# Second expert layer with W2 as the weights over both batches, its result turned back in blocks of 128 slots, and first fills on a cleared buffer

## The chip, the cores and the metric

One core of a Trainium2 chip runs the whole program as one launch. The time is the device time of an execution in microseconds (us). "Span" is the time from the first to the last instruction of the profiled execution.

## What is computed

A decoder of two layers over x of shape (2, 512, 128), batch 2. Layer 0: gated linear attention, cross attention over 77 context rows with 16 heads, and a mixture of 8 experts whose every expert runs on all tokens. Layer 1: a causal attention, cross attention again, and a mixture of 8 experts with a capacity: each batch's tokens go to their two best experts, an expert takes at most 80 tokens of a batch (its slots), and later ones are dropped. Each part is added to x. The change touches the last part, and the first few microseconds of the program:

```python
x = x + _L0_attn_ref(_layernorm(x), ...)          # gated linear attention
...
x = x + _L1_ffn_ref(_layernorm(x), Wr, W1, b1, W2, b2)

def _L1_ffn_ref(x, Wr, W1, b1, W2, b2):            # K = 2, capacity = 80, 8 experts, hidden 512
    probs = jax.nn.softmax(x @ Wr, axis=-1)
    topk_probs, topk_experts = jax.lax.top_k(probs, K)
    ...
    buf = buf.at[e_flat, b_idx, pos_c].add(x_rep * keep[..., None])
    h = jax.nn.relu(jnp.einsum('ebnc,ech->ebnh', buf, W1) + b1[:, None, None, :])
    y = jnp.einsum('ebnh,ehc->ebnc', h, W2) + b2[:, None, None, :]
    y_tok = y[e_flat, b_idx, pos_c] * keep[..., None] * p_flat[..., None]
    return y_tok.reshape(B, T, K, C).sum(axis=2)
```

## The kernel before

Every engine has an instruction stream of its own, in an order written out by hand; semaphores (the names in `s.`) join them. x stays in the on-chip buffer as eight tiles of 128 tokens (`X`), four for each batch. TensorE's results go to eight banks of 512 columns (`bank[0]` to `bank[7]`).

The start. SyncE's queue loads batch 0 of x, a block of early weights with the identity matrix (`early_sb`), batch 1 of x, masks, and a block of all later small weights (`work_sb`, in which the biases `b2` stand repeated on all 128 partitions, 1024 columns). GpSimd's queue loads `half_sb`, the constants in 16 bits. VectorE makes the statistics of a batch and normalises it (`ln_moments`, `ln_norm`, lines 596 to 620), ScalarE makes the reciprocal deviation between them (`ln_rstd`), TensorE turns the four tiles into `bank[7]` (`ln`, line 992) and ScalarE moves the turned batch to `nT` (`ln_out`). TensorE first waits for `half_sb` and runs `FILL_START` = 7 fills, matmuls of 512 columns on constants whose result nobody reads (`warm`, line 987):

```python
pe.wait_ge(s.half_in, 16)
warm(FILL_START, bank[6])
pe.wait_ge(s.early_in, 16)
ln(LN_X, 0)
```

After them come the projections of batch 0 and then of batch 1. ScalarE's order at the start is: deviation and `nT` of batch 0, deviation of batch 1, two sigmoids of batch 0's gate product, one of its query product, `nT` of batch 1, and so on.

The end. `disp` holds for each token tile, expert and slot a 1 where the token sits (VectorE), `wdisp` the same times the token's weight for the expert (GpSimd). TensorE's `dispatch` gathers the tokens into slots; ScalarE moves them to `xd` (128 features by expert, batch, slot). Then a loop of rounds `e` runs over the experts, with the second layer one round behind the first and the combine one round behind that. In a round TensorE does (lines 1389 to 1425):

- the first layer of expert e: four matmuls, W1's chunk of 128 hidden units as weights, the 160 slots of both batches as the moving side, into `bank[2]` and `bank[3]`. VectorE adds b1, cuts at zero and writes `h1` (two buffers);
- for each batch, four turns of `wdisp` (128 tokens by the 80 slots of expert e) into `bank[b]`, which ScalarE copies to `dpT` (80 partitions by 512 tokens);
- the second layer of expert e-1, batch by batch: four matmuls with the 80 slots of `h1` as weights and W2's chunk of 128 columns as the moving side, into `bank[4 + b]`: the result is already slots by features. VectorE adds b2 and writes `y1` (80 partitions, two buffers);
- the combine of expert e-2, batch by batch: four matmuls, `dpT` (80 slots by 128 tokens) as weights and `y1` as the moving side, summed over the experts in `bank[6 + b]`.

After the last round VectorE adds `bank[6 + b]` to x, batch by batch, and SyncE stores it.

Of the kernel before, what the change touches and what calls it, by code (L numbers as in the profile page):

```python
# [8 lines left out]
ALU = mybir.AluOpType  # L9
ACT = mybir.ActivationFunctionType  # L10
# [3 lines left out]
BF16 = mybir.dt.bfloat16  # L14
# [4 lines left out]
B, S, D = 2, 512, 128  # L19
P = 128  # L20
TPB = S // P
# [15 lines left out]
CAP = int(S / E1 * 1.25)  # L37
LEVELS = 8
# [29 lines left out]
def columns(*parts):  # L68
# [17 lines left out]
    ("bo0", D), ("bo1", D), ("abv", D), ("br0", E0), ("b2", E1 * D),  # L86
# [6 lines left out]
FILL_START = 7  # L93
# [3 lines left out]
def program(nc, x, early, glamask, work, half, padmask, keymask, keyrows, ffn0, ffn1, out):  # L97
    ctx = ExitStack()
    with ctx:
        def sb(name, shape, dt=F32):  # L100
            return ctx.enter_context(nc.sbuf_tensor(name, shape, dt))
# [13 lines left out]
        tiny = sb("tiny", [P, 1])  # L115

        def wk(name, lo=0, n=None):
            at, size = WORK[name]
            return work_sb[:, at + lo:at + (size if n is None else lo + n)]
# [19 lines left out]
        dpT = region_a[0:CAP, 0:B * E1 * S].rearrange("p (b e t) -> p b e t", b=B, e=E1)  # L139
# [61 lines left out]
        region_d, offset_d = arena("region_d", nx + nh + 2 * B * D)  # L201
        xd = region_d[:, 0:nx].rearrange("p (e b c) -> p e b c", e=E1, b=B)
        h1 = region_d[:, nx:nx + nh].rearrange("p (i c n) -> p i c n", i=2, c=C1)
        y1 = region_d[0:CAP, nx + nh:].rearrange("p (i b d) -> p i b d", i=2, b=B)
# [12 lines left out]
        kT_mm kT_ready vrep vr_kept vb_ready kblk_ready setup maskrow rowm maskT bo_mm bo_ready  # L217
# [6 lines left out]
        h_mm h_ready y_mm y_ready comb final""".split()  # L224
# [134 lines left out]
        def _(act):  # L359
# [235 lines left out]
        def _(dve):  # L595
# [29 lines left out]

            dve.memset(tiny[:, :], EPS).then_inc(s.setup, 1)
# [330 lines left out]
            for e in range(E1 + 1):  # L957
                if e < E1:
                    for c in range(C1):
                        q = e * C1 + c  # L960
                        dve.wait_ge(s.h_mm, q // 2 + 1)
                        if e >= 2 and c == 0:
                            dve.wait_ge(s.y_mm, B * (e - 1))
                        last = dve.tensor_scalar(h1[:, e % 2, c, :], bank[2 + c // 2][:, (c % 2) * B * CAP:(c % 2 + 1) * B * CAP],  # L964
                                                 wk("b1", q, 1), 0.0, ALU.add, ALU.max)
                        if c % 2:
                            last.then_inc(s.h_ready, 1)
                if e >= 1:
                    for b in range(B):
                        n = B * (e - 1) + b  # L970
                        dve.wait_ge(s.y_mm, n + 1)
                        if e - 1 >= 2:
                            dve.wait_ge(s.comb, e - 2)
                        dve.tensor_tensor(y1[:, (e - 1) % 2, b, :], bank[4 + b][0:CAP, 0:D],
                                          wk("b2", (e - 1) * D, D)[0:CAP, :], ALU.add).then_inc(s.y_ready, 1)
            for b in range(B):
                dve.wait_ge(s.comb, E1 + b)
                xs = X[:, b * TPB:(b + 1) * TPB, :].rearrange("p j d -> p (j d)")
                dve.tensor_tensor(xs, xs, bank[6 + b][:, :], ALU.add).then_inc(s.final, 1)
# [3 lines left out]
        def _(pe):  # L983
            def mm(o, l, r, start=True, stop=True, **kw):
                return pe.matmul(o, lhsT=l, rhs=r, start=start, stop=stop, **kw)  # L985

            def warm(n, o):

                for _ in range(n):
                    mm(o[:, 0:512], hf("ident"), half_sb[:, 0:512].bitcast(BF16))  # L990
# [17 lines left out]
            pe.wait_ge(s.half_in, 16)  # L1008
            warm(FILL_START, bank[6])
# [379 lines left out]
            for e in range(E1 + 2):  # L1389
                if e < E1:  # L1390
                    for c in range(C1):
                        q = e * C1 + c
                        if e and c % 2 == 0:
                            pe.wait_ge(s.h_ready, q // 2 - 1)
                        last = mm(bank[2 + c // 2][:, (c % 2) * B * CAP:(c % 2 + 1) * B * CAP], ffn1_sb[:, e, 0, c * P:(c + 1) * P],
                                  xd[:, e, :, :].rearrange("p b c -> p (b c)"))
                        if c % 2:
                            last.then_inc(s.h_mm, 1)

                    for b in range(B):  # L1400
                        if e:
                            pe.wait_ge(s.dpT_ready, B * (e - 1) + b + 1)
                        else:
                            pe.wait_ge(s.wdisp, (b + 1) * TPB)
                        for j in range(TPB):
                            last = pe.transpose(bank[b][0:CAP, j * P:(j + 1) * P], wdisp[:, b * TPB + j, e, :], ident)  # L1406
                        last.then_inc(s.dpT, 1)
                if 1 <= e <= E1:
                    pe.wait_ge(s.h_ready, 2 * e)
                    for b in range(B):  # L1410
                        if e >= 2:
                            pe.wait_ge(s.y_ready, B * (e - 2) + b + 1)
                        for c in range(C1):
                            last = mm(bank[4 + b][0:CAP, 0:D], h1[:, (e - 1) % 2, c, b * CAP:(b + 1) * CAP],
                                      ffn1_sb[:, e - 1, 1, c * P:(c + 1) * P], start=(c == 0), stop=(c == C1 - 1))
                        last.then_inc(s.y_mm, 1)
                if e >= 2:
                    for b in range(B):
                        pe.wait_ge(s.y_ready, B * (e - 2) + b + 1)
                        pe.wait_ge(s.dpT_ready, B * (e - 2) + b + 1)  # L1420
                        for j in range(TPB):
                            last = mm(bank[6 + b][:, j * P:(j + 1) * P], dpT[:, b, e - 2, j * P:(j + 1) * P], y1[:, (e - 2) % 2, b, :],
                                      start=(e == 2 and j == 0), stop=(e == E1 + 1), skip_group_check=True)
                        if b == B - 1 or e == E1 + 1:
                            last.then_inc(s.comb, 1)
# [79 lines left out]
```

## Time and profile before

| what | us |
|---|---|
| runs shown | 336.96, 337.65, 340.54 (median 337.65) |
| profiled execution | 336.95 |
| its span | 335.0 |
| TensorE busy in the span | 288.0 (86%) |
| VectorE, ScalarE, GpSimd busy | 193.9, 137.0, 59.7 |

PE is TensorE (PEld its loading of weights), DVE VectorE, ACT ScalarE, POOL GpSimd, SP SyncE. L985 is the line of the helper through which all matmuls go, so a matmul is told by the names of its operands; L1002 and L1406 are turns. The expert part reads: `region_d,region_e` with 128x160 is the first layer, L1406 the turns of `wdisp`, `region_e,region_d` the second layer, `region_d,region_a` the combine. A matmul of two 32-bit operands shows as two instructions. Matmuls overlap, so the step from one start to the next is what one takes on the engine, and a shown duration is longer than that.

### The profile page before, as it was taken

What the parts mean: (1) busy time and instruction counts of PE and PEld (TensorE: products, weight loads), DVE (VectorE), ACT (ScalarE), POOL (GpSimd) and SP (SyncE); (2) the same over time, 40 slices, a digit from 0 to 9 for tenths busy, and PEclk for the clock granted to TensorE, in tenths of its full rate; (3) what the DMA queues carried; (4) which work ended last, traced back from release to release, by engine and by line L of the source; (5) the groups of instructions that cost most, each with busy time, mean ns of one, the idle gap of its engine ahead of it and who ended that gap; (6) DMA issues with size and microseconds to landing.
All of it is one profiled execution on the core that took longest, in us unless ns stands there. A gap on an engine that the chain in (4) does not pass through costs nothing.

```text
span 335.0 us, 5636 instructions
## 1 busy us (share of the span) xinstructions
PE 288.0 (86%) x2194; PEld 225.6 (67%) x2199; DVE 193.9 (58%) x527; ACT 137.0 (41%) x245; POOL 59.7 (18%) x74
## 2 busy tenths in 40 slices
PE   2999996689996988999799996876998767899995
PEld 0479873256664667888678884654565544799995
DVE  3218988466764465576643477677576479442322
ACT  2563013148677353252533633564767221321210
POOL 4007981129000100100000001001000147400000
PEclk9999999959999799999999999997999999999999
DMA  7760008000000000000000019100000000000002
GB/s 258 270 288 2 1 2 249 1 4 0 2 0 3 2 0 0 2 1 2 0 0 2 0 30 407 68 2 0 2 0 2 2 1 0 2 0 2 2 0 63
DMA packets 4089, 13.99 MB, mean 42 GB/s; under 512 B 241, under 2 KB 2320, under 8 KB 3680
## 3 DMA queue, kind: packets, MB, share of 16 engines
q1 hardware_dynamic: 2832, 11.18, 8.7%
q0 software_dynamic: 1232, 2.47, 2.6%
q8 instruction: 17, 0.28, 0.3%
q14 instruction: 8, 0.07, 0.1%
HBM read 13.12 MB, written 0.52 MB: 41 GB/s over the span
## 4 chain that ended last, share of the span: by engine, by line
PE 67%; DVE 18%; ACT 7%; issue 6%; DMA 2%; POOL 1%; DVEq 0%; POOLq 0%; ACTq 0%
PE banks L985 58%; PE banks L1202 4%; PE banks L1002 2%; DVE rowmax L853 2%; DVE stats L603 2%; PE banks L1406 2%; DVE N L618 2%; DVE disp L797 2%; DVE region_c L857 2%; DMA half_sb<-in_half 2%; DVE X L918 1%; ACT nT L376 1%; ACT region_c L436 1%; DVE moments L607 1%; DVE amax L811 1%
## 5 line engine op out<-in xcount | busy, mean ns | idle before, releaser
L538 ACT ACTIVATE region_a<-banks 128x512 f32<-128x512 f32 x32 | 19.0, 597 | 44.8 <-PE banks L985 44.8
L908 DVE TENSOR_TENSOR region_a<-banks,region_a 128x512 f32<-128x512 f32 x32 | 21.7, 687 | 25.8 <-ACT region_a L538 25.6
L1202 PE MATMUL banks<-early_sb,region_c 128*103 128x128 f32 (+1 forms) x192 | 30.6, 297 | 3.5 <-ACT region_c L436 2.0
L985 PEld LDWEIGHTS banks<-region_b,region_a 128*128 128x128 f32 x256 | 30.8, 192 | 3.5 <-issue 2.4
L985 PE MATMUL banks<-region_b,region_a 128*128 128x128 f32 x256 | 31.3, 275 | 1.8 <-DVE X L918 1.8
L853 DVE TENSOR_REDUCE rowmax<-banks 128x16 f32<-128x1232 f32 x16 | 23.0, 1439 | 16.6 <-PE banks L985 16.4
L985 PE MATMUL banks<-region_a 128*128 128x128 f32 (+2 forms) x236 | 32.3, 287 | 0.0
L1202 PEld LDWEIGHTS banks<-early_sb,region_c 128*103 128x103 f32 (+1 forms) x192 | 24.6, 168 | 10.9 <-issue 4.0
L985 PEld LDWEIGHTS banks<-region_a 128*128 128x128 f32 x236 | 29.5, 191 | 2.5 <-DVE region_a L655 0.6
L985 PE MATMUL banks<-xhi,whi 128*128 128x512 f32 x64 | 27.8, 434 | 1.4 <-DVE region_a L908 1.3
L985 PE MATMUL banks<-xlo,whi 128*128 128x512 f32 x64 | 25.3, 395 | 0.0
L985 PE MATMUL banks<-xhi,wlo 128*128 128x512 f32 x64 | 25.3, 395 | 0.0
L857 DVE TENSOR_TENSOR region_c<-banks,rowmax 128x1232 f32<-128x1232 f32 x16 | 23.1, 1442 | 3.1 <-PE banks L1202 2.6
L985 PE MATMUL banks<-half_sb 128*128 128x512 bf16 (+1 forms) x68 | 18.2, 386 | 6.7 <-DMA half_sb<-in_half 6.4
L918 DVE SCALAR_TENSOR_TENSOR X<-banks,coef,X 128x128 f32<-128x128 f32 x64 | 18.0, 345 | 9.6 <-PE banks L985 9.6
L501 ACT ACTIVATE region_c<-region_c 128x1232 f32<-128x1232 f32 x16 | 19.6, 1225 | 6.7 <-DVE region_c L857 6.6
L985 PE MATMUL banks<-region_c,qT 32*128 32x308 f32 x128 | 14.0, 510 | 7.8 <-DVE region_c L857 7.0
L591 ACT COPY region_a<-banks 80x512 f32<-80x512 f32 x16 | 8.5, 582 | 27.6 <-PE banks L1406 27.6
L1002 PE MATMUL banks<-early_sb,N 128*128 128x128 f32 x56 | 10.1, 310 | 10.5 <-DVE N L618 10.5
L964 DVE TENSOR_SCALAR region_d<-banks,work_sb 128x160 f32<-128x160 f32 x32 | 10.1, 378 | 13.5 <-PE banks L985 13.5
L618 DVE TENSOR_SCALAR N<-X,moments,rstd 128x128 f32<-128x128 f32 x48 | 13.4, 342 | 7.2 <-ACT rstd L369 7.2
L1002 PEld LDWEIGHTS banks<-early_sb,N 128*128 128x128 f32 x56 | 7.4, 159 | 15.0 <-DVE N L618 13.8
(163 smaller groups left out, 523.5 us busy)
## 6 DMA issues: line engine op xcount, KB each, us to landing
region_e<-in_ffn SPq DMA_DIRECT2D x1, 4096.0 KB, 12.6
region_b<-in_ffn SPq DMA_DIRECT2D x1, 3072.0 KB, 10.0
whi<-in_ffn POOLq DMA_DIRECT2D x1, 2048.0 KB, 8.7
work_sb<-in_work SPq DMA_DIRECT2D x1, 1765.0 KB, 10.8
X<-in_x SPq DMA_DIRECT2D x2, 256.0 KB, 4.3
region_a<-in_glamask SPq DMA_DIRECT2D x1, 512.0 KB, 7.1
out<-X SPq DMA_DIRECT2D x2, 256.0 KB, 2.4
early_sb<-in_early SPq DMA_DIRECT2D x1, 448.5 KB, 3.7
```

Source lines behind the costliest of these rows:

```text
L501: act.activation(probs[:, g % 2, :], probs[:, g % 2, :], ACT.Exp, scale=XSCALE).then_inc(s.exp_ready, 1)
L538: act.activation(gact[:, u % 2, :], bank[2 * (u % 2)][:, :], ACT.Silu).then_inc(s.act, 1)
L591: act.copy(dpT[:, b, e, :], bank[b][0:CAP, :]).then_inc(s.dpT_ready, 1)
L618: last = dve.tensor_scalar(N[:, b * TPB + j, :], src[:, b * TPB + j, :], moments[:, j, 0:1], rstd[:, j:j + 1], ALU.subtract, ALU.mult)
L853: dve.tensor_reduce(mx, sc, AX.X, ALU.max).then_inc(s.rmax, 1)
L857: dve.tensor_tensor(probs[:, g % 2, :].rearrange("p (m h k) -> p m h k", m=NG, h=GH), sc, mx.rearrange("p m (h one) -> p m h one", one=1). ...
L908: dve.tensor_tensor(hid[:, i % 2, c, :], bank[2 * (u % 2) + 1][:, :], gact[:, u % 2, :], ALU.mult).then_inc(s.hid, 1)
L918: last = dve.scalar_tensor_tensor(out=X[:, t, :], in0=bank[4][:, j * P:(j + 1) * P], scalar=coef[:, t, e:e + 1], in1=X[:, t, :], op0=ALU.m ...
L964: last = dve.tensor_scalar(h1[:, e % 2, c, :], bank[2 + c // 2][:, (c % 2) * B * CAP:(c % 2 + 1) * B * CAP], wk("b1", q, 1), 0.0, ALU.add, ...
L985: return pe.matmul(o, lhsT=l, rhs=r, start=start, stop=stop, **kw)
L1002: last = pe.transpose(bank[7][:, j * P:(j + 1) * P], N[:, b * TPB + j, :], ident)
L1202: last = pe.transpose(bank[4 + n % 2][0:r, k * P:(k + 1) * P], probs[:, g % 2, at:at + r], ident)
```

## The change

**The second layer** takes W2's chunk of 128x128 as the weights and the 160 slots of both batches of `h1` as the moving side, four matmuls for an expert into one bank (`bank[4]`), features by slots. VectorE adds b2, now one column for an expert, and writes it into `yT`, a row of all 640 slots of each batch. The 640 slots are then cut into five blocks of 128 that take no heed of expert borders: as soon as the experts under a block are done (`YT_AT`: rounds 3, 5, 6, 8, 9), TensorE turns the block of both batches into `bank[5]`, VectorE copies it to `y1`, and the combine of this block follows with a sum over 128 slots. **The dispatch weights** are turned in the same blocks of 128 slots, two blocks in each of the rounds 0 to 4 (`DPT_AT`), by ScalarE's copy from `bank[0]` and `bank[1]` as before. **The first layer's** results are taken out by both engines: hidden chunks 0 and 1 by VectorE, 2 and 3 by ScalarE with Relu.

**The start**: VectorE's first instruction clears `blank` (128x512, 16 bits), and TensorE's first fills, now 16, run on it and wait for that only. The wait for `half_sb` goes to the fills before the first layer's output projection.

```diff
-FILL_START = 7
+FILL_START = 16
...
+SLOTS = E1 * CAP
+NY = SLOTS // P
+YT_AT = [-(-P * (k + 1) // CAP) + 1 for k in range(NY)]
+DPT_AT = [[(n // NY, n % NY) for n in range(B * NY) if n // 2 == it] for it in range(NY)]
...
-    ("bo0", D), ("bo1", D), ("abv", D), ("br0", E0), ("b2", E1 * D),
+    ("bo0", D), ("bo1", D), ("abv", D), ("br0", E0), ("b2", E1),
...
@@ scalar @@
-            for n in range(E1 * B):
-                e, b = n // B, n % B
-                act.wait_ge(s.dpT, n + 1)
-                act.copy(dpT[:, b, e, :], bank[b][0:CAP, :]).then_inc(s.dpT_ready, 1)
+            for it in range(E1):
+                for c in (2, 3):
+                    act.wait_ge(s.h_mm, 2 * it + 2)
+                    if it >= 2 and c == 2:
+                        act.wait_ge(s.y_mm, it - 1)
+                    last = act.activation(h1[:, it % 2, c, :], bank[3][:, (c % 2) * B * CAP:(c % 2 + 1) * B * CAP], ACT.Relu,
+                                          bias=wk("b1", it * C1 + c, 1))
+                last.then_inc(s.h_act, 1)
+                for n, (b, k) in enumerate(DPT_AT[it] if it < NY else ()):
+                    act.wait_ge(s.dpT, 2 * it + n + 1)
+                    act.copy(dpT[:, b, k, :], bank[n][:, :]).then_inc(s.dpT_ready, 1)
@@ vector @@
+            dve.memset(blank[:, :], 0.0).then_inc(s.blank, 1)
             dve.memset(tiny[:, :], EPS).then_inc(s.setup, 1)
...
-            for e in range(E1 + 1):
...
+            for it in range(E1 + 2):
+                if it < E1:
+                    dve.wait_ge(s.h_mm, 2 * it + 1)
+                    if it >= 2:
+                        dve.wait_ge(s.y_mm, it - 1)
+                    for c in range(2):
+                        last = dve.tensor_scalar(h1[:, it % 2, c, :], bank[2][:, c * B * CAP:(c + 1) * B * CAP],
+                                                 wk("b1", it * C1 + c, 1), 0.0, ALU.add, ALU.max)
+                    last.then_inc(s.h_dve, 1)
+                for k in range(NY):
+                    if YT_AT[k] == it:
+                        dve.wait_ge(s.yt, k + 1)
+                        dve.tensor_copy(y1[:, :, k, :], bank[5][:, 0:B * D].rearrange("p (b d) -> p b d", b=B)).then_inc(s.yt_ready, 1)
+                if 1 <= it <= E1:
+                    e = it - 1
+                    dve.wait_ge(s.y_mm, e + 1)
+                    dve.tensor_scalar(yT[:, :, e * CAP:(e + 1) * CAP], bank[4][:, 0:B * CAP].rearrange("p (b c) -> p b c", b=B),
+                                      wk("b2", e, 1), None, ALU.add).then_inc(s.y_ready, 1)
@@ tensor @@
-            pe.wait_ge(s.half_in, 16)
-            warm(FILL_START, bank[6])
+            pe.wait_ge(s.blank, 1)
+            for _ in range(FILL_START):
+                mm(bank[6][:, :], blank[:, 0:P], blank[:, :])
             pe.wait_ge(s.early_in, 16)
...
             pe.wait_ge(s.state_ready, 3 * B)
+            pe.wait_ge(s.half_in, 16)
...
-            for e in range(E1 + 2):
...
+            for it in range(E1 + 2):
+                if it < E1:
                     for c in range(C1):
+                        if it and c == 0:
+                            pe.wait_ge(s.h_dve, it)
+                        if it and c == 2:
+                            pe.wait_ge(s.h_act, it)
+                        last = mm(bank[2 + c // 2][:, (c % 2) * B * CAP:(c % 2 + 1) * B * CAP], ffn1_sb[:, it, 0, c * P:(c + 1) * P],
+                                  xd[:, it, :, :].rearrange("p b c -> p (b c)"))
                         if c % 2:
                             last.then_inc(s.h_mm, 1)
+                for n, (b, k) in enumerate(DPT_AT[it] if it < NY else ()):
+                    if it:
+                        pe.wait_ge(s.dpT_ready, 2 * it + n - 1)
+                    pe.wait_ge(s.wdisp, (b + 1) * TPB)
+                    for j in range(TPB):
+                        w = wdisp[:, b * TPB + j, :, :].rearrange("p e c -> p (e c)")
+                        last = pe.transpose(bank[n][:, j * P:(j + 1) * P], w[:, k * P:(k + 1) * P], ident)
+                    last.then_inc(s.dpT, 1)
+                for k in range(NY):
+                    if YT_AT[k] == it:
+                        pe.wait_ge(s.y_ready, it - 1)
+                        if k:
+                            pe.wait_ge(s.yt_ready, k)
+                        for b in range(B):
+                            last = pe.transpose(bank[5][:, b * D:(b + 1) * D], yT[:, b, k * P:(k + 1) * P], ident)
+                        last.then_inc(s.yt, 1)
+                if 1 <= it <= E1:
+                    e = it - 1
+                    pe.wait_ge(s.h_dve, it)
+                    pe.wait_ge(s.h_act, it)
+                    if e:
+                        pe.wait_ge(s.y_ready, e)
+                    for c in range(C1):
+                        last = mm(bank[4][:, 0:B * CAP], ffn1_sb[:, e, 1, c * P:(c + 1) * P], h1[:, e % 2, c, :],
+                                  start=(c == 0), stop=(c == C1 - 1))
+                    last.then_inc(s.y_mm, 1)
+                for k in range(NY):
+                    if YT_AT[k] == it:
+                        pe.wait_ge(s.yt_ready, k + 1)
+                        for b in range(B):
+                            pe.wait_ge(s.dpT_ready, b * NY + k + 1)
+                            for j in range(TPB):
+                                last = mm(bank[6 + b][:, j * P:(j + 1) * P], dpT[:, b, k, j * P:(j + 1) * P], y1[:, b, k, :],
+                                          start=(k == 0 and j == 0), stop=(k == NY - 1), skip_group_check=True)
+                            if k == NY - 1:
+                                last.then_inc(s.comb, 1)
```

## Rows read from the trace of the kernel before

**Rows 1.** The page: the span, and the shares of the chain that ended last
```profile
span 335.0 us, 5636 instructions
...
PE 67%; DVE 18%; ACT 7%; issue 6%; DMA 2%; POOL 1%; DVEq 0%; POOLq 0%; ACTq 0%
```

**Rows 2.** The chain of waits, 0 to 25 us: start, length, what
```profile
1.26 5.07 DMA half_sb<-in_half
...
6.38 3.17 PE banks L985 x7
9.54 0.87 PE banks L1002 x4
...
11.09 4.83 PE banks L985 x6
15.92 0.45 PE banks L1002 x4
...
16.39 0.60 ACT nT L376
16.99 0.48 ACT region_a L393
...
17.52 7.49 PE banks L985 x47
```

**Rows 3.** The timeline, 0 to 14 us: start, length, engine, line, operation, idle before
```profile
0.80 0.06 DVE L626 MEMSET tiny<- 128x1 f32 x1 [0.80 <-PEq L1499]
...
5.33 1.12 DVE L618 TENSOR_SCALAR N<-X,moments,rstd 128x128 f32<-128x128 f32 x4 [0.60 <-ACT rstd L369]
...
7.78 0.87 DVE L603 BATCH_NORM_STATS2 stats<-X 128x6 f32<-128x128 f32 x4 [1.34 <-DMA X<-in_x]
...
8.69 0.38 DVE L607 BATCH_NORM_AGGREGATE moments<-stats 128x2 f32<-128x6 f32 x4
...
10.93 0.29 ACT L367 ACTIVATE logvar<-moments,tiny 128x4 f32<-128x4 f32 x1
...
11.47 1.28 ACT L386 ACT_TABLE_LOAD   x1
...
13.20 0.60 ACT L386 ACTIVATE region_a<-banks 128x512 f32<-128x512 f32 x1 [0.44 <-PE banks L985]
```

**Rows 4.** The whole chain of waits: the first expert pass and the last addition
```profile
287.27 1.35 PE banks L985 x8
...
331.54 0.69 DVE X L979
```

**Rows 5.** The timeline of one steady round of TensorE, and the last weighting on GpSimd
```profile
281.56 6.58 POOL L352 TENSOR_TENSOR region_c<-disp,coef 128x640 f32<-128x640 f32 x4 [2.14 <-DVE disp L797]
...
298.54 1.25 PE L985 MATMUL banks<-region_d,region_e 128*128 128x160 f32 x8
...
299.63 1.04 PE L1406 MATMUL banks<-early_sb,region_c 128*80 128x128 f32 x8
...
300.50 1.91 PE L985 MATMUL banks<-region_e,region_d 128*80 128x128 f32 x16
...
302.25 1.95 PE L985 MATMUL banks<-region_d,region_a 80*128 80x128 f32 x16
...
304.03 1.25 PE L985 MATMUL banks<-region_d,region_e 128*128 128x160 f32 x8
```

**Rows 6.** Groups by line and form, 287 to 335 us: busy, mean ns, idle before
```profile
L964 DVE TENSOR_SCALAR region_d<-banks,work_sb 128x160 f32<-128x160 f32 x32 | 10.1, 378 | 13.5 <-PE banks L985 13.5
...
L591 ACT COPY region_a<-banks 80x512 f32<-80x512 f32 x16 | 8.5, 582 | 27.6 <-PE banks L1406 27.6
```

**Rows 7.** One tile's instructions: ns shortest, median, longest
```profile
L401 ACT ACTIVATE kT<-banks,work_sb x2: 382/386/389, 25.4 to 25.7; 128x154 f32<-128x154 f32 x2
```

**Rows 8.** Windows: busy of each engine, granted clock, transfers
```profile
66.00:76.00 10.00, 8.02 (x39) 5.36 (x40) 6.87 (x16) 4.43 (x7) 2.65 (x3) 0.52 0.01 3
...
287.00:331.00 44.00, 43.73 (x381) 43.59 (x382) 15.04 (x49) 8.73 (x17) 1.14 (x1) 1.00 0.00 1
```

More of the change, by code:

```diff
@@ L115, in program @@
         tiny = sb("tiny", [P, 1])
+        blank = sb("blank", [P, 512], BF16)
         def wk(name, lo=0, n=None):
@@ L138, in program @@
         state = region_a[:, 11 * NT * P:].rearrange("p (b c e) -> p b c e", b=B, c=3)
-        dpT = region_a[0:CAP, 0:B * E1 * S].rearrange("p (b e t) -> p b e t", b=B, e=E1)
+        ndp, nyt = B * NY * S, B * SLOTS
+        dpT = region_a[:, 0:ndp].rearrange("p (b k t) -> p b k t", b=B, k=NY)
+        yT = region_a[:, ndp:ndp + nyt].rearrange("p (b n) -> p b n", b=B)
+        y1 = region_a[:, ndp + nyt:ndp + 2 * nyt].rearrange("p (b k d) -> p b k d", b=B, k=NY)
         region_b, offset_b = arena("region_b", E0 * 3 * I0)
@@ L200, in program @@
         nx, nh = E1 * B * CAP, 2 * C1 * B * CAP
-        region_d, offset_d = arena("region_d", nx + nh + 2 * B * D)
+        region_d, offset_d = arena("region_d", nx + nh)
         xd = region_d[:, 0:nx].rearrange("p (e b c) -> p e b c", e=E1, b=B)
         h1 = region_d[:, nx:nx + nh].rearrange("p (i c n) -> p i c n", i=2, c=C1)
-        y1 = region_d[0:CAP, nx + nh:].rearrange("p (i b d) -> p i b d", i=2, b=B)
         vrep_sb = region_d[:, 0:B * NJ * 2 * D].rearrange("p (b j n) -> p b j n", b=B, j=NJ)
@@ L216, in program @@
         o_ready og_ready x_gla p_out
-        kT_mm kT_ready vrep vr_kept vb_ready kblk_ready setup maskrow rowm maskT bo_mm bo_ready
+        kT_mm kT_ready vrep vr_kept vb_ready kblk_ready blank setup maskrow rowm maskT bo_mm bo_ready
         q_mm xq_ready score rmax probs_ready exp_ready pT pT_ready pv heads_r log_r rsum_r
@@ L223, in program @@
         b_shift b_exp b_sum b_rec b_prob selp selh pos slot n_hi n_lo disp wdisp xd xd_ready dpT dpT_ready
-        h_mm h_ready y_mm y_ready comb final""".split()
+        h_mm h_dve h_act y_mm y_ready yt yt_ready comb final""".split()
         s = namedtuple("Signals", names)(*[ctx.enter_context(nc.semaphore(n)) for n in names])
@@ L956, in _ @@
             dispatch_rows(1, (0, TPB))
-            for e in range(E1 + 1):
[L958 to L975, printed above, removed]
+            for it in range(E1 + 2):
[16 more added lines that the diff above has]
+                                      wk("b2", e, 1), None, ALU.add).then_inc(s.y_ready, 1)
@@ L976, in _ @@
             for b in range(B):
-                dve.wait_ge(s.comb, E1 + b)
+                dve.wait_ge(s.comb, b + 1)
                 xs = X[:, b * TPB:(b + 1) * TPB, :].rearrange("p j d -> p (j d)")
@@ L1388, in _ @@
             pe.wait_ge(s.ffn1_in, 16)
-            for e in range(E1 + 2):
-                if e < E1:
+            for it in range(E1 + 2):
+                if it < E1:
                     for c in range(C1):
[L1392 to L1396, printed above, removed]
+                        if it and c == 0:
[4 more added lines that the diff above has]
+                                  xd[:, it, :, :].rearrange("p b c -> p (b c)"))
@@ L1397, in _ @@
                         if c % 2:
                             last.then_inc(s.h_mm, 1)
[L1400 to L1425, printed above, removed]
+                for n, (b, k) in enumerate(DPT_AT[it] if it < NY else ()):
[6 more added lines that the diff above has]
+                    last.then_inc(s.dpT, 1)
@@ L1484 @@
         "bo0": row(a["L0_xattn_bo"]), "bo1": row(a["L1_xattn_bo"]), "abv": row(a["L1_attn_bv"]),
-        "br0": row(a["L0_ffn_br"]), "b2": row(a["L1_ffn_b2"]),
+        "br0": row(a["L0_ffn_br"]), "b2": a["L1_ffn_b2"].T,
         "headmask": head, "summask": rows, "slots": both(CAP, -BIG), "experts": both(E0)})
```

## The prediction

> **What bounds the kernel now.** I read the page first (span, shares of the chain), then the chain of waits at both ends, then the timeline of the two stretches that the diff touches. The profiled execution took 336.95 us, of which 335.0 are the span [rows 1]; 1.95 lie around it. Two thirds of the chain that ended last is TensorE [rows 1], so passes taken off it count where it is the last to arrive, and nothing is got where it waits.
>
> At the start it is the last to arrive. The chain begins with the 5.07 us of the transfer of the mask constants, then the seven fills that wait for it, and only then the four turns of the first normalised batch [rows 2], although VectorE had that batch ready at 5.33 + 1.12 = 6.45 [rows 3]. The fills delay the turns by 9.54 - 6.45 = 3.1 us, and the clock is still at its lower level (1.2 GHz) when they end: the four turns take 0.87 us, the four at 15.92 take 0.45 [rows 2]. The six passes from 11.09 (0.81 us each [rows 2]) also run at the lower level.
>
> At the end it is the bound throughout. From 287.27 (first expert pass) to 331.54 (the last addition) the chain is TensorE alone [rows 4], busy 43.73 of 44 us at a granted 1.00, the upper level [rows 8]. One steady round of an expert, start to start [rows 5]: first layer 8 passes, 298.54 to 299.63 = 1.09; 8 turns of the dispatch weights 0.87; second layer 16 passes 1.75; combine 16 passes 1.78; together 5.49, and eight of them 43.9.
>
> **The change in the expert loop.** Passes: a matmul of this type shows as two instructions, a turn as one [rows 5].
> - First layer: unchanged, 8 x 1.09 = 8.72.
> - Second layer: W2's 128x128 chunk becomes the weight and the 160 slots of both batches move past it. That is the first layer's shape, so 8 passes and 1.09 for an expert where 16 passes took 1.75: 8.72 for all, 5.3 less.
> - Turning the dispatch weights: 10 blocks of four turns for 16, at 0.87 / 2 each: 4.35, 2.6 less. The weight of such a turn widens from 80 to 128 columns; the four turns with 128-column weights at 15.92 took 0.45 [rows 2], which is the same pace.
> - New: turning the result, 10 turns, 10 x 0.109 = 1.09.
> - Combine: 10 groups of 8 passes for 16 groups: 80 x 1.78 / 16 = 8.90, 5.3 less. Rows of the weight go from 80 to 128; the pace is set by the columns (0.109 with 128 rows in the second layer, 0.111 with 80 in the combine [rows 5]).
>
> Passes alone: 31.8. Now what waits. One bank holds the second layer's result, one the turned blocks, so each is emptied before it is filled again. The price of an emptying: the last pass shows 0.16 us beyond its step (16 passes from 302.25 show 1.95 us against a step sum of 1.78 [rows 5]), VectorE needs 0.378 for 128x160 [rows 6], two handovers 0.09 (0.02 from 15.92 + 0.45 to ScalarE at 16.39, 0.05 from 16.99 + 0.48 to TensorE at 17.52 [rows 2], rounded up): 0.63. For the 128x256 copy of the turned blocks I take 0.45, an estimate between 0.378 for 160 columns and 0.582 for 512 [rows 6], so 0.70 in all. I walked the rounds with these prices: the block turns of rounds 3, 5 and 6 come after a first layer (1.09), which hides the emptying of the second layer's result; the copies lie beside the second layer (1.09). Bare are two places: round 8, where no first layer is left and block 3 needs expert 6's result at once (0.63), and round 9, where block 4 is turned, copied and combined with nothing between (0.70). Loop after: 31.8 + 1.3 = 33.1; gain 43.9 - 33.1 = **10.8**. No waits at all would give 12.1.
>
> ScalarE takes two of the four emptyings of the first layer: 128x154 with a bias took it 0.386 [rows 7], so a pair about 0.7, plus two block copies of 0.58 [rows 6] in rounds 0 to 4, under 1.9 of a round of 3.05 there. Should its Relu bring a table load (1.28 us [rows 3]), it would fall into the first round, where ScalarE waits for the first passes; bounds 0 and 1.3, I take 0. VectorE has two emptyings, one result and at most one copy in a round, about 1.6 of at least 2.2. The dispatch weights of batch 1 are needed from round 2 (from 287.27 + 6.2) and are done at 288.14 [rows 5]. The smaller bias table takes 0.52 MB off a transfer that nothing here waits for: 0.
>
> **The change at the start.** Fills no longer wait for a transfer but for a clearing of 128x512 on VectorE, which begins at 0.80 [rows 3]. No row shows that clearing: bounds 0.06 (128x1 cleared [rows 3]) and 0.6 (80x512 copied on ScalarE [rows 6]); fills thus begin at 0.9 to 1.5, I take 1.35, nearer the wide row. Behind the clearing on VectorE stands the small constant that releases ScalarE's first table load (1.28 us like the later one [rows 3]); even at 1.5 + 1.3 it is over before batch 0 is normalised at 5.33 [rows 3]: covered. Sixteen fills at the lower level, 3.17 / 7 = 0.45 each [rows 2], end at 8.6; at the upper level throughout they would end at 5. The fills run unbroken for longer than the 4.83 us that TensorE had run unbroken from 11.09 when its clock was seen up at 15.92 [rows 2], so I take it that the clock is up when they end.
>
> What is late next: ScalarE. Its order is: move the turned batch 0, then the statistics of batch 1, the table load, four evacuations. Batch 1's moments are there at 8.69 + 0.38 = 9.07 [rows 3], set by its transfer (statistics at 7.78), which the change leaves alone. In the trace its logarithm and root came late, behind the moved batch 0; now they begin at 9.1; the load followed 11.47 - 10.93 = 0.54 behind the logarithm's start [rows 3], so it runs 9.65 to 10.95, and the first sigmoid, which began at 13.20 because its matmul had just ended [rows 3], begins at 10.95. Three steps of 0.49 behind it (an activation of 0.60 overlaps the next: 16.39 to the copy that ends at 16.99 + 0.48 [rows 2]) move batch 1 at 12.4, where it was at 16.39 [rows 2]: 4.0 earlier, with TensorE's turns at 7.5 to 8.4, its products at 0.8 per pair all in time. If the fills last until 8.6, ScalarE's move of batch 0 ends at 9.7 and all is 0.5 later. I take **3.8**; what follows from 17.52 [rows 2] is bound by TensorE and moves as a whole. Ends of this term: 0.9 (clock not raised: only the earlier end of the fills, 9.54 - 8.6) and 5.0 (batch 1's transfer 1.2 us earlier as well).
>
> **Sum.** 336.95 - 10.8 - 3.8 = 322.35 for an execution like the profiled one. That one lies 0.70 under the median of the three runs (337.65), so 323.0 is predicted.
>
> **Rivals.**
> - *Clear fills don't raise the clock.* The new operands are all zero; the old ones weren't, and no row shows such fills. Then turns and first products stay at the lower level, the gain at the start is 0.9: 325.9. For it: the first four microseconds of fills in the trace raised nothing (0.87 for the turns behind them [rows 2]). Against: they began late and were broken by a wait of 0.7. The Trainium skill (TensorE: Matmul & The Clock Gate, Part 1) says that the gate watches how busy the array is and speaks of dependence on data only for another limiter; by that zeros count as work and 323.0 stands; no row here decides it.
> - *Handovers eat the loop.* If all five block turns and all five copies stand bare, at 0.63 and 0.70, that is 6.7 for the 1.3 counted, 5.4 more: 328.4. For it: one bank each, three engines in a ring. Against: in the old loop it was VectorE and ScalarE that waited for TensorE, 13.5 and 27.6 us [rows 6], with TensorE busy 43.73 of 44 [rows 8].
> - *The clock falls elsewhere.* From 66 to 76 us the granted clock was 0.52, with 8.02 busy [rows 8]; at the upper level these passes take 4.0 less. A stage that comes 4 us sooner may miss this stretch (319) or meet another (327). The Trainium skill (same page, Part 1) lets the switching point of one kernel differ from run to run; the three times differ by 3.6 us.
> - *Slower: the loop loses the upper clock.* In rounds 7 to 9 TensorE now pauses, and a fifth of the loop's instructions are turns (50 of 258; before 64 of 384). If the whole loop ran at the lower level it would cost 31.8 more: 354.8; slower than before from 46% of its passes on (14.6 / 31.8). The old loop, with a sixth of turns, held 1.00 [rows 8], so I give it little. The Trainium skill (same page, Part 4) says that turns don't count as busy in the way matmuls do, which speaks for this rival; no row shows how many turns that takes.
>
> **How the numbers follow.** Forecast 0.67 (own range 320.5 to 324.7: start 3.5 to 5, loop 9.5 to 12.1); clear fills 0.12; handovers 0.10; clock elsewhere 0.08, half each way; slower 0.03. The range 319 to 328.5 takes in all but the last and a few tails. One per cent, 3.4 us, is about what a measurement of this kernel can tell from no change. All cases but the last are faster by more; I leave 0.02 for a meeting of the costs.
>
> **What would show it.** After: turns of batch 0 before 9 us and 0.45 long; the first sigmoid near 11 with no wait for TensorE; the loop from its first pass to the last addition 33.4 us for 44.3, second-layer passes in steps of 0.137, TensorE bare twice for 0.6 to 0.7 in the last two rounds and nowhere else over 0.2. Wrong it would be by turns of 0.87 at the start, by a wait in every round on VectorE's result, or by a granted clock under 1.00 in the loop.

## The result

| kernel | median us (runs) | ratio to before, 95% interval |
|---|---|---|
| before | 337.3 (4) | 1 |
| changed | 325.75 (324.97 to 326.75, 4) | 0.9687 [0.9636, 0.9738] |

The change makes the kernel 3.1% faster; 323.0 was forecast, in a range of 319 to 328.5. The profiled execution took 324.97 us, its span is 323.2, its mean granted clock 0.963 (0.975 in the profiled execution before). Runs over 1.5% above the fastest of their kernel are left out of the ratios, so a ratio can differ a little from that of the medians.

The start, in the timeline of the changed kernel (answering to [rows 2, 3]); the last line is the gate product of batch 0, which stood at 17.52 before:

```profile
0.85 0.27 DVE L640 MEMSET blank<- 128x256 uint32 x1 [0.85 <-PEq L1526]
...
1.18 6.54 PE L999 MATMUL banks<-blank 128*128 128x512 bf16 x16 [1.18 <-DVE blank L640]
...
7.55 0.60 PE L1016 MATMUL banks<-early_sb,N 128*128 128x128 f32 x4
7.68 0.87 DVE L617 BATCH_NORM_STATS2 stats<-X 128x6 f32<-128x128 f32 x4 [1.19 <-DMA X<-in_x]
...
9.55 1.28 ACT L393 ACT_TABLE_LOAD   x1
...
10.84 0.60 ACT L393 ACTIVATE region_a<-banks 128x512 f32<-128x512 f32 x1
...
12.29 0.62 ACT L383 ACTIVATE nT<-banks 128x512 f32<-128x512 f32 x1
...
13.44 1.16 PE L999 MATMUL banks<-early_sb,region_a 128*128 128x128 f32 x8 [0.43 <-ACT region_a L400]
```

Every step lies where the forecast put it: the fills from 1.18, turns before 9 at the upper level (0.60 in the timeline, which shows the same 0.60 for the four that [rows 2] have at 0.45), the first sigmoid at 10.84 with no wait, the product 17.52 - 13.44 = 4.08 earlier.

The expert loop, in the timeline of the changed kernel (answering to [rows 4, 5]): round 3, and the two bare places:

```profile
286.14 1.35 PE L999 MATMUL banks<-region_d,region_e 128*128 128x160 f32 x8 [0.55 <-ACT region_d L586]
...
295.39 1.04 PE L1423 MATMUL banks<-early_sb,region_c 128*128 128x128 f32 x8
296.26 0.38 PE L1431 MATMUL banks<-early_sb,region_a 128*128 128x128 f32 x2
296.48 1.25 PE L999 MATMUL banks<-region_d,region_e 128*128 128x160 f32 x8
297.57 1.95 PE L999 MATMUL banks<-region_a 128*128 128x128 f32 x16
299.35 1.25 PE L999 MATMUL banks<-region_d,region_e 128*128 128x160 f32 x8
...
310.76 2.34 PE L999 MATMUL banks<-region_d,region_e 128*128 128x160 f32 x16
313.58 0.44 PE L1431 MATMUL banks<-early_sb,region_a 128*128 128x128 f32 x2 [0.48 <-DVE region_a L988]
...
316.73 0.38 PE L1431 MATMUL banks<-early_sb,region_a 128*128 128x128 f32 x2
317.63 2.05 PE L999 MATMUL banks<-region_a 128*128 128x128 f32 x16 [0.52 <-DVE region_a L984]
...
319.72 0.69 DVE L993 TENSOR_TENSOR X<-X,banks 128x512 f32<-128x512 f32 x1 [0.21 <-PE banks L999]
```

The second layer of an expert steps from 296.48 to 297.57 = 1.09, a combine of both batches from 297.57 to 299.35 = 1.78, and only two places in the loop wait for VectorE. From the first pass to the last addition it is 319.72 - 286.14 = 33.58, for 331.54 - 287.27 = 44.27 before: 10.69 less.

So start and loop alone would give 14.8. The profiled executions differ by 336.95 - 324.97 = 12.0. What is missing lies between them, in the stretch from the gate product to the first expert pass, where the two programs do the same work. It took 287.27 - 17.52 = 269.75 before and 286.14 - 13.44 = 272.70 after: 2.95 longer. One place of it is shown here in the timeline of before and then of after: the turns of the norm before the second attention and the down products behind them.

```profile
163.84 0.66 PE L1002 MATMUL banks<-early_sb,N 128*128 128x128 f32 x4 [2.28 <-DVE N L618]
164.33 1.95 PE L985 MATMUL banks<-region_b,region_a 128*128 128x128 f32 x16
```

```profile
159.57 0.66 PE L1016 MATMUL banks<-early_sb,N 128*128 128x128 f32 x4 [2.28 <-DVE N L632]
160.07 3.04 PE L999 MATMUL banks<-region_b,region_a 128*128 128x128 f32 x16
```

The pause in front is the same 2.28 us. Behind it the sixteen passes took 1.95 before and 3.04 after: the granted clock fell to its lower level. The windows there, before and after (columns as in [rows 8]):

```profile
164.00:166.00 2.00, 2.00 (x19) 2.00 (x19) 0.69 (x1) 1.13 (x2) 0.00 (x0) 1.00 0.00 0
```

```profile
159.80:161.80 2.00, 2.00 (x15) 2.00 (x14) 0.69 (x1) 1.07 (x2) 0.00 (x0) 0.73 0.00 0
```

Before there were three low stretches, stretches at the lower level, in all (from 66.3 for 10.2 us, from 110.7 and 230.2 for 3.4 each); after, these three came at the corresponding work (within 0.5 us) and two more, from 160.7 and 218.7, of 3.4 us each. In the chain of waits each of the two cost 1.6, at the same work (before, then after):

```profile
164.49 20.81 PE banks L985 x130
...
221.33 3.36 PE banks L985 x32
```

```profile
160.23 22.41 PE banks L999 x130
...
218.68 4.97 PE banks L999 x32
```

Over the first the lead of the changed kernel shrinks from 4.26 to 2.66, over the second from 2.65 to 1.04.

### The profile page after: what moved, and what is told of

Read it like the earlier page. It is cut to its first block, busy times and chain, and to the rows that moved or that the text cites. A ratio compares the mean times of both kernels' runs of the same rounds, so it can differ in the third digit from the quotient of the medians.

```text
span 323.2 us, 5396 instructions
## 1 busy us (share of the span) xinstructions
PE 280.5 (87%) x2082; PEld 216.0 (67%) x2082; DVE 189.9 (59%) x509; ACT 138.7 (43%) x255; POOL 59.8 (18%) x74
## 4 chain that ended last, share of the span: by engine, by line
PE 64%; DVE 19%; ACT 8%; issue 6%; DMA 2%; POOL 1%; SPq 0%; DVEq 0%; ACTq 0%; POOLq 0%
PE banks L999 55%; PE banks L1218 4%; DVE stats L617 2%; DVE rowmax L868 2%; DVE N L632 2%; PE banks L1016 2%; DVE disp L812 2%; DVE region_c L872 2%; DMA X<-in_x 2%; PE banks L1423 1%; DVE X L933 1%; ACT region_c L443 1%; DVE moments L621 1%; ACT nT L383 1%; DVE amax L826 1%
## 5 line engine op out<-in xcount | busy, mean ns | idle before, releaser
L999 PE MATMUL banks<-region_a 128*128 128x128 f32 (+2 forms) x316 | 43.0, 288 | 0.5 <-DVE region_a L984 0.5
L999 PEld LDWEIGHTS banks<-region_a 128*128 128x128 f32 x316 | 39.8, 195 | 3.6 <-DVE region_a L984 0.8
L999 PEld LDWEIGHTS banks<-region_b,region_a 128*128 128x128 f32 x256 | 31.8, 197 | 3.5 <-issue 2.4
L999 PE MATMUL banks<-region_b,region_a 128*128 128x128 f32 x256 | 32.4, 281 | 1.8 <-DVE X L933 1.8
L933 DVE SCALAR_TENSOR_TENSOR X<-banks,coef,X 128x128 f32<-128x128 f32 x64 | 18.0, 343 | 10.7 <-PE banks L999 10.7
L999 PE MATMUL banks<-region_d,region_e 128*128 128x160 f32 x128 | 19.5, 300 | 0.5 <-ACT region_d L586 0.5
L999 PEld LDWEIGHTS banks<-region_d,region_e 128*128 128x128 f32 x128 | 17.7, 190 | 0.8 <-ACT region_d L586 0.8
L443 ACT COPY region_a<-banks 103x512 f32<-103x512 f32 (+1 forms) x24 | 13.3, 586 | 11.0 <-PE banks L1218 10.9
```

Of the source, the lines that this page charges most:

```text
L443: act.copy(ptT[buf][0:r, NG * j:NG * j + NG, t, :], bank[4 + (NJ * g + j) % 2][0:r, :].rearrange("p (c q) -> p c q", c=NG)).then_inc(s.pT_ ...
L933: last = dve.scalar_tensor_tensor(out=X[:, t, :], in0=bank[4][:, j * P:(j + 1) * P], scalar=coef[:, t, e:e + 1], in1=X[:, t, :], op0=ALU.m ...
```

## The experiments

**Theory.** Loop and start are worth what they show at their own places; between them the earlier start met pauses of TensorE after which the clock fell, and these low stretches took 3 us back. **Rivals.** The gain of the start is lost to another bound on the way (a transfer, another engine); or the low stretches lie beside other waits and cost nothing.

**Start only.** The old expert loop with the new start:

```diff
-FILL_START = 7
+FILL_START = 16
...
+            dve.memset(blank[:, :], 0.0).then_inc(s.blank, 1)
...
-            pe.wait_ge(s.half_in, 16)
-            warm(FILL_START, bank[6])
+            pe.wait_ge(s.blank, 1)
+            for _ in range(FILL_START):
+                mm(bank[6][:, :], blank[:, 0:P], blank[:, :])
...
+            pe.wait_ge(s.half_in, 16)
```

> Only the start is changed (cleared buffer, 16 fills); the expert loop is the old one. Clock theory: the start gives 4.1 us at the first projections of batch 1 and that much arrives at 156 us; if the two new low-clock stretches (near 160 and 218 us) come again, the first expert pass begins 1.1 us earlier than before and the time is 336; without them 333. Rival (the gain of the start is lost to another bound on the way, a transfer or another engine): about 336 with a granted clock no lower than before.

337.94 (12 runs) against 338.12 (17 runs of before on this chip): ratio 0.9999 [0.9943, 1.0055]. By itself the start gives nothing that can be measured; up to 1.9 us would not have been seen. Neither 336 nor 333 came out. Its mean granted clock was at or under 0.960 in 10 of 12 runs, that of before in 5 of 17. Among runs of like clock something is left: seven of the new start at 0.959 have a mean span of 335.8, the five of before at 0.959 and 0.960 one of 336.8; at 0.974 it is 331.0 (one run) for 333.1 (five). By these few runs the start is worth 1 to 2 us at an equal clock, not 4, and more time at the lower level hides it. The profiled execution is the slowest of the twelve (341.43). Its trace has the product at 14.49 (batch 1's transfer came later than in the changed kernel, statistics at 8.73) and seven low stretches, six of them ahead of the expert loop. The window from product to first expert pass, in the kernel before and then here:

```profile
17.52:287.27 269.75, 233.56 (x1782) 176.61 (x1787) 172.38 (x451) 121.67 (x217) 54.57 (x64) 0.97 0.09 32
```

```profile
14.49:289.79 275.30, 238.81 (x1782) 179.54 (x1787) 172.42 (x451) 121.48 (x217) 54.56 (x64) 0.95 0.10 35
```

The work in it is that of before, 1782 passes, in 275.30 us for 269.75, at a clock of 0.95 for 0.97. That is the sign of the clock theory; the first rival asked for a clock no lower than before.

**Loop only.** The new loop with the old start:

```diff
-FILL_START = 16
+FILL_START = 7
...
-            pe.wait_ge(s.blank, 1)
...
+            pe.wait_ge(s.half_in, 16)
+            warm(FILL_START, bank[6])
...
```

> Only the expert loop is changed; the start is the old one. Clock theory: the loop is worth 10.7 us by itself and the low-clock stretches are those of before (three, mean clock 0.975): 10.7 under the kernel before, 326.5, hardly more than the whole change. Rival (the new loop slows the stages ahead of it): more than 328.

325.59, ratio 0.9669 [0.9583, 0.9756]: the loop carries the whole change. In the trace it took 319.00 - 285.41 = 33.59, with the three low stretches of before and 269.70 between product and first pass, as before (269.75). The trace shows one thing more, the start in the timeline:

```profile
7.12 3.02 PE L997 MATMUL banks<-half_sb 128*128 128x512 bf16 x7 [7.12 <-DMA half_sb<-in_half]
9.98 0.60 PE L1014 MATMUL banks<-early_sb,N 128*128 128x128 f32 x4
11.27 2.84 PE L997 MATMUL banks<-nT,early_sb 128*128 128x512 f32 x6 [0.69 <-ACT nT L382]
...
15.71 0.49 PE L997 MATMUL banks<-early_sb,region_a 128*128 128x128 f32 x2 [0.27 <-ACT region_a L399]
```

Here the same seven old fills were followed by the upper level, six products in 2.84 us where [rows 2] show 4.83, and the gate product is at 15.71, not 17.52. The start that the forecast was made against was the costlier of the two.

**Pauses filled.** The changed kernel with fills in seven pauses of TensorE:

```diff
+FILL_PAUSE = {(0, 1): (12, 4), (0, 2): (5, 6), (1, 2): (9, 7)}
...
+                n, k = FILL_PAUSE.get((l, i), (0, 0))
+                warm(n, bank[k])
...
+                            warm(12, bank[7])
                             ln(LN_X1, 1)
...
+                    if (l, i) == (0, NT + 1):
+                        warm(6, bank[0])
...
+                            warm(9, bank[6])
                             ln(LN_ATT, 0)
...
+                    if i == len(UNITS):
+                        warm(7, bank[6])
```

> The changed kernel with 5 to 12 fills put into seven pauses of TensorE of 1.3 to 3.0 us (first three rounds of the first cross attention, its last projection, the norm before the second attention, the last unit of the first experts, two places of the second cross attention). Clock theory: no stretch under 1.00 between 20 and 290 us, the two new ones and the three old ones go: 317 to 321. Rival (the low stretches lie beside other waits and cost nothing): 325 to 326.

319.46, ratio 0.9486 [0.9419, 0.9553]. One low stretch is left, from 252.6; the window:

```profile
13.15:279.31 266.16, 240.81 (x1836) 178.22 (x1846) 172.36 (x451) 121.28 (x217) 54.52 (x64) 0.99 0.10 37
```

TensorE has 49 instructions more and takes 6.5 us less than in the same stretch of the changed kernel (1787 in 272.70). The low stretches do cost time, the old ones too.

**Bare emptyings covered.** The changed kernel with block 2's combine behind the second layer of round 7, and half of block 3's behind block 4's turns:

```diff
+COMB_AT = [[(0, 0), (0, 1)] if it == 3 else [(1, 0), (1, 1)] if it == 5 else [(2, 0), (2, 1)] if it == 7 else
+           [(3, 0)] if it == 8 else [(3, 1), (4, 0), (4, 1)] if it == 9 else [] for it in range(10)]
...
```

> The changed kernel with the combine of block 2 moved behind the second layer of round 7 and one half of block 3's combine moved behind block 4's turns, so that both bare emptyings of the loop lie beside other passes. If these two waits are what the loop pays beyond its passes: 1.2 us less, loop 32.3 instead of 33.6, time 324.5. If the waits only move: the same as the changed kernel, 325.7.

324.23, ratio 0.9577 [0.949, 0.9664]. The loop took 320.42 - 288.32 = 32.10, 1.48 less than 33.58, and the end of its timeline has no wait:

```profile
315.12 0.38 PE L1441 MATMUL banks<-early_sb,region_a 128*128 128x128 f32 x2
315.35 1.25 PE L1001 MATMUL banks<-region_d,region_e 128*128 128x160 f32 x8
316.43 1.05 PE L1001 MATMUL banks<-region_a 128*128 128x128 f32 x8
317.32 0.38 PE L1441 MATMUL banks<-early_sb,region_a 128*128 128x128 f32 x2
317.54 2.84 PE L1001 MATMUL banks<-region_a 128*128 128x128 f32 x24
```

The two waits were the whole of what the loop paid beyond its passes. The medians of this and the changed kernel differ by as much (1.5), which the intervals don't part.

**Both starts with all pauses filled.** The kernel before, and the kernel with the new start alone, each with ten pauses filled: the seven, and

```diff
-FILL_GLA = (10, 3, 4, 3, 4)
-FILL_ROUTING = (12, 8, 4, 6)
+FILL_GLA = (16, 3, 4, 3, 4)
+FILL_ROUTING = (22, 8, 4, 6)
...
+                    if i == NT + 1:
+                        warm(4 if l else 6, bank[0])
```

> The kernel before with fills in ten pauses of TensorE (the seven of the run with filled pauses, the pause ahead of the first output projection, the last projection of the second cross attention, the pause ahead of the routing), so that the clock doesn't fall between 20 and 290 us. Clock theory: the old kernel, too, pays for its low stretches: 331 to 333 against 337 to 338. Rival (the low stretches cost nothing): 337.

> The start alone changed, with the same fills in the ten pauses. Clock theory: with no falls left to eat it, the new start shows its own worth against the old kernel with filled pauses: 4.1 us where the old seven fills leave the clock low, 1.9 where they raise it, so 2 to 4 less. Rival (the gain of the start is lost on the way for another reason): no difference between the two.

330.78, ratio 0.9792 [0.9733, 0.985], and 329.17, ratio 0.9728 [0.966, 0.9797]. The old kernel alone gains 2.1% from fills (1.5 to 2.7% by its interval). The new start is then ahead by 1.6 in the medians, a little less than the 2 to 4 expected; the intervals overlap. The two traces show more. Neither has a low stretch on the way from product to first pass (the new one's begins 0.2 us before its end), and there they take the same time (old start, then new):

```profile
15.31:279.82 264.51, 243.41 (x1856) 179.46 (x1867) 172.37 (x451) 121.40 (x217) 54.61 (x64) 1.00 0.10 36
```

```profile
13.89:278.44 264.55, 243.44 (x1856) 179.47 (x1867) 172.38 (x451) 121.39 (x217) 54.60 (x64) 1.00 0.10 37
```

So with no low stretch between, the 1.42 us at the product arrive at the first pass (1.38): no transfer and no other engine takes them. But from 278.2 the new start ran at the lower level for 3.4 us, into the old expert loop; this took 45.87 for 44.27, and the gain of the trace was gone again (329.56 for 329.33).

**All filled, loop reordered.** The changed kernel with the ten pauses filled and the order above:

> The changed kernel with the ten pauses filled and both bare emptyings of the loop covered. If the terms add: 10.7 + 1.2 under the run with the start alone and filled pauses, 317 to 318.5, and 1 to 1.5 under the changed kernel with seven filled pauses (319.5).

317.75, ratio 0.9378 [0.9321, 0.9436]. The terms add to within a microsecond: 329.17 - 10.7 - 1.5 = 317.0. In this trace, too, the clock was at the lower level from 276.2 to 283.0, into the expert loop, which took 34.60 where the reordered loop above took 32.10.

**No first fills.** The changed kernel with ten pauses filled and `FILL_START = 0`:

> The changed kernel with the ten pauses filled but no fills at the start. The turns of batch 0 begin at 6.5 at the lower level and the products of batch 0 stay there; ScalarE's chain behind batch 1's transfer then waits for the turned batch 1 near 13.8 instead of 12.4. If the sixteen fills are worth something beyond the dropped wait: 1.5 to 3 above the changed kernel with filled pauses. If ScalarE's chain hides it all: the same.

320.71, ratio 0.9482 [0.9429, 0.9534]; the reordered kernel above without its 1.5 would be at 319.2, so the fills are worth about 1.5, an estimate from these two runs. The loop took 36.46 for 33.58, with the lower level from 278.8 to 285.6, about as long as in the run above. The timeline has the turns at 6.88 at the lower level and the product at 15.03, later than with fills (13.0 to 13.9 in the three runs above with the new start and filled pauses), no later than in the old start (15.3 to 17.5):

```profile
6.88 1.09 PE L1017 MATMUL banks<-early_sb,N 128*128 128x128 f32 x4 [6.88 <-DVE N L633]
8.66 4.77 PE L1000 MATMUL banks<-nT,early_sb 128*128 128x512 f32 x6 [0.69 <-ACT nT L384]
...
15.03 1.16 PE L1000 MATMUL banks<-early_sb,region_a 128*128 128x128 f32 x8 [0.27 <-ACT region_a L401]
```

**First layer on VectorE alone.** ScalarE's Relu loop goes, VectorE empties all four chunks:

```diff
-                for c in (2, 3):
-                    act.wait_ge(s.h_mm, 2 * it + 2)
...
-                    for c in range(2):
+                    for c in range(C1):
+                        if c == 2:
+                            dve.wait_ge(s.h_mm, 2 * it + 2)
...
```

> The changed kernel with all four emptyings of the first layer on VectorE again (add and cut at zero), ScalarE left with the copies of the turned dispatch weights. If the split between the two engines carries the loop: VectorE has up to 2.1 us in a round of 2.2 and comes late with the copies of the turned blocks, the loop takes 0.3 to 1.5 longer (34 to 35 for 33.6). If the split is idle, since TensorE paces every round: 33.6 and the same time within 0.5.

326.28, ratio 0.9666 [0.9586, 0.9746]. This run and the three behind it are from another chip, where the changed kernel takes 324.76 (below); the median is 1.5 more than that, not the 0.5 expected, and the intervals overlap. The loop took 318.80 - 285.02 = 33.78, 0.2 more: the waits expected on VectorE came to no more than that, and the split is nearly idle, because TensorE paces the rounds.

**Fewer fills ahead of the routing.** As the reordered kernel with filled pauses, with `FILL_ROUTING[0]` back at 12:

> The changed kernel with nine pauses filled (the fills ahead of the routing back to 12) and both bare emptyings covered. The 22 fills ahead of the routing were followed by a low stretch near 277 in three runs. If the fills themselves brought it on: no low stretch near 277, 316 to 317. If not: as with ten pauses, 317.7.

316.14, ratio 0.9394 [0.933, 0.946]: no low stretch near 277 in its trace and a loop of 32.10 again, as expected if the 22 fills bring that stretch on; one from 262 came instead. Whether it is better than the run with 22 these two, one trace each and from two chips, don't tell.

**Ones for zeros.** `dve.memset(blank[:, :], 1.0)`:

> The changed kernel with the buffer of the first fills set to one instead of zero. If zeros count like other operands for the clock: the turns of batch 0 take 0.45 in both and the time is that of the changed kernel. If ones raise it sooner: the fills end before 7 us in every run.

327.19, ratio 0.972 [0.9663, 0.9778]. Turns of batch 0 at 7.22 in 0.60 us for four, as with zeros (7.55, 0.60). The time was expected to be that of the changed kernel and is 2.4 above its median on this chip, with intervals that just overlap; the trace has 27.3 us at the lower level, and whether the ones have a part in that is not shown.

**The changed kernel again.**

> The changed kernel as it is, beside the others on the same chip. If low stretches decide: runs at a mean clock near 0.963 give spans of 323, those near 0.957 about 325, and the ratio to the kernel before stays 0.96 to 0.97.

324.76 (319.27 to 326.37), ratio 0.9552 [0.9427, 0.9677]. Spans of 322.9 at 0.963 and 324.1 and 324.6 at 0.958, as expected; the ratio lies under the 0.96 to 0.97 expected (that of the medians is 0.959). The profiled execution had 0.984 and a span of 317.5. Its chain of waits has the first pass and the last addition at

```profile
280.45 1.35 PE banks L999 x8
...
314.03 0.69 DVE X L993
```

which is again a loop of 33.58. It is the same program as the one whose first pass came at 286.14; the start was 0.76 earlier (product at 12.68), the other 4.9 lie between product and loop. Its window and that of the first trace:

```profile
12.68:280.45 267.77, 230.93 (x1782) 175.32 (x1787) 172.46 (x451) 121.58 (x217) 54.51 (x64) 0.98 0.10 36
```

```profile
13.44:286.14 272.70, 236.81 (x1787) 178.95 (x1787) 172.26 (x451) 121.69 (x217) 54.61 (x64) 0.96 0.10 35
```

All traces of this stretch, in order of their time at the lower level (summed over short windows from what each is short of 1.00, doubled, since the lower level is half):

| kernel | at the lower level, us | product to first pass, us |
|---|---|---|
| before, filled | 0 | 264.5 |
| start only, filled | 0.2 | 264.6 |
| no first fills | 1.0 | 264.7 |
| all filled, reordered | 1.7 | 264.9 |
| nine filled, reordered | 3.4 | 264.7 |
| changed, seven filled | 3.4 | 266.2 |
| changed, again | 10.2 | 267.8 |
| before; loop only | 17.1 | 269.7; 269.7 |
| first layer on VectorE | 20.5 | 271.8 |
| changed | 23.9 | 272.7 |
| bare emptyings covered; ones | 27.3 | 274.3; 274.3 |
| start only | 27.3 | 275.3 |

Against the 264.5 of the trace with none, a microsecond at the lower level cost 0.3 to 0.5 in the traces from seven filled pauses on down, whichever loop or start stood around it. The price depends on the place: with nine filled, the stretch from 262.2 lay on fills for the most part (eight in 3.08 us from 263.26) and cost hardly anything, 0.2 in all.

## Why the prediction was right, and what in it was not

- **The passes of the loop** were counted right: 10.8 forecast, 10.69 measured. The bare places were the two named, 0.64 (310.76 + 16 x 0.136 to 313.58) and 0.68 (316.95 to 317.63) for 0.63 and 0.70.
- **The emptyings** lay where they were put; two of ScalarE's took 0.68 in the trace. That the others are hidden is shown by the loop's timeline, which waits nowhere else; that even two more on VectorE are, by the run on VectorE alone (0.2).
- **The start** was right for the trace that it was worked out from (4.08 measured, 4.0 walked, 3.8 taken), and mis-sized for the kernel: the step took one execution's start for the kernel's. Other traces of the old start have the product at 15.31 and 15.71; the ten of the new one lie from 12.68 to 14.49, 13.5 in the mean. In eight of these the product comes 5.76 or 5.77 us behind the start of batch 1's statistics (7.68 to 13.44 in the first trace): the transfer of batch 1, from whose landing the forecast walked these steps, sets it, and it varies from execution to execution (statistics from 6.5 to 8.7). By these traces the term is 1.8 to 2.2 against the two cheaper old starts and 4.0 against the profiled one.
- **"Moves as a whole"** is the step that failed. As for the waits it holds: with no low stretch between, 1.42 us at the product became 1.38 at the first pass. But TensorE's speed is not a constant of the program: a pause that was harmless in one execution brought 3.4 us at the lower level in another. In the profiled pair this took back 2.95 of 4.08; over the runs of the start alone nothing was left that could be measured. So the gain came out at 11.55 (337.3 to 325.75) where 14.3 were forecast (to 323.0), and the result lies in the range because the loop, most of the sum, was right. The forecast had this as a rival at 0.04 (327) and named the mechanism; the chance was too small.
- **The other rivals** fell, the last of them by its price. The turns behind the fills ran at the upper level with zero operands as with ones. The Trainium skill (TensorE: Matmul & The Clock Gate, Part 1) has the gate watch how busy the array is, and these traces agree: four turns in 0.60 behind either. Handovers did not eat the loop. In the traces of the changed kernel the loop kept 1.00 with its turns. It did not always: four traces have the lower level in the first rounds, two in the old loop (start alone, from 290.2, and with filled pauses, from 278.2) and two in the new (from 276.2 and 278.8). It cost them 1.6 to 2.9 us, far from the 31.8 of the rival. Three of the four had 22 fills ahead of the routing.
- **Left open:** why the new start met more low stretches than the old, and how far it does so at all. Of its twelve runs ten stand at or under a mean clock of 0.960; of the kernel before it is 5 of 17 and 4 of 10 on that chip, but 6 of 11 on the other. In the two traces of the old start without filled pauses the low stretches came at the same work to 0.05 us (48.80 and 48.77 us behind the product, 93.17 and 93.14, 212.64 and 212.60); with the new start they came at varying work. What holds or moves them no run here sets; the level of the first products alone does not do it, as the six in front took 4.83 us in the one trace and 2.84 in the other.

## What to carry to other kernels

Count TensorE's passes by shape and walk the rounds with the emptyings: a stage that TensorE fills is then forecast to a few tenths. A gain at the front of a long program is no gain at its end until the stretch between them has been compared at the same work: mark one instruction on each side and look at the granted clock between. Where pauses of 1 to 3 us are scattered through it, cheap fills in them can be worth more than such a gain: here 6 to 7 us to the changed kernel and 7 to 8 to the old one, by medians and by ratios. Look at what follows them, too: in three of the four traces with ten pauses filled the clock fell later, at the head of the expert loop.

## What was not expected of the hardware

- One program, 319.27 to 326.37 us: spans of 317.5 and 324.6 at mean granted clocks of 0.984 and 0.958. The loop had no part in it in the two executions traced (spans of 317.5 and 323.2): 33.58 in both.
- At the start the granted clock reads 1.00 in the windows although fills step at 0.43 (0.21 at the upper level, as the last ones of the repeated run, 16 in 5.53 us for 6.54); there the passes' durations tell the level, the record doesn't.
- Clearing 128x512 of 16 bits took VectorE 0.27 us, as 256 words of 32 bits; setting it to one ran as 512 of 16 bits and took 0.48.
